# Layer 1 attention: the exponentials of both half banks in one operation

## The diff under test

A beat's two exponentials of 128x512 become one of 128x1024 over both halves of S2, which waits for both products and adds 2 to `exp_done` when it ends. The waits of TensorE are unchanged in the text: product j of beat s waits for `exp_done` at 2s + j - 1.

```diff
@@ -1670,9 +1670,8 @@
                 at = 4 * n + kt
                 if i % 2 == 0:
                     wait(act, pv_done, at - SLICES + 1)
-                for j in range(2):
-                    act.wait_ge(s2_ready, 2 * s + j + 1)
-                    act.activation(PT[:, at % SLICES, 2 * hp + j, :], S2[:, j, :], ACT.Exp, scale=HP ** -0.5).then_inc(exp_done, 1)
+                act.wait_ge(s2_ready, 2 * s + 2)
+                act.activation(PT[:, at % SLICES, 2 * hp:2 * hp + 2, :], S2[:, :, :], ACT.Exp, scale=HP ** -0.5).then_inc(exp_done, 2)
```

## The program it belongs to

```python
def _L1_xattn_ref(query, context, Wq, bq, Wkv, bkv, Wout, bout):
    ...
    scores = jnp.einsum('bhid,bhjd->bhij', q, k) * SCALE
    attn = jax.nn.softmax(scores, axis=-1)
    out = jnp.einsum('bhij,bhjd->bhid', attn, v)
    out = jnp.transpose(out, (0, 2, 1, 3)).reshape(B, LQ, H * D)
    return out @ Wout + bout
...
x = x + _L0_xattn_ref(...)
x = x + _L0_ffn_ref(...)
x = x + _L1_xattn_ref(...)
x = x + _L1_ffn_ref(...)
```

## Baseline

| what | value |
|---|---|
| median of 3 runs | 1360.05 us (1356.23 to 1360.28) |
| profiled execution, its own time | 1361.4 us |
| span of the profiled execution | 1359.7 us |
| TensorE matmul busy | 1171.7 us (86%) |
| VectorE busy | 735.9 us (54%) |
| ScalarE busy | 535.9 us (39%) |
| first and last start of the exponentials changed | 713.5 and 1008.5 us |
| from 713 to 1010 us: PE, DVE, ACT busy | 267.73, 185.42, 163.88 us |
| ScalarE idle before these exponentials, until scores came | 86.7 us, 84 times |
| TensorE's weight loads for these scores, idle until an exponential | 15.3 us, 51 times |

### One profiled run, no edit

How to read it: one execution, slowest core, us unless ns; L and a number is a source line. 1 busy time by engine, 2 the same in 40 slices (tenths; PEclk the granted TensorE clock), 3 DMA queues, 4 the chain that set the end, 5 groups by cost and what they waited for, 6 DMA issues and landing times. The chain is left out here.

```text
span 1359.7 us, 20546 instructions
## 1 busy us (share of the span) xinstructions
PE 1171.7 (86%) x6794; PEld 770.3 (57%) x6795; DVE 735.9 (54%) x1374; ACT 535.9 (39%) x1096; POOL 406.0 (30%) x443
## 2 busy tenths in 40 slices
PE   4789897199999999997558989899986999999987
PEld 1324334199999999997223435344443755555544
DVE  5566733165566456643366755767616634444447
ACT  2176552053345335522405644546551422323210
POOL 4122445342244224400502112110001246666520
PEclk7587765589999999999758987889896899999999
DMA  3510200233224322301542432322107442222243
GB/s 105 186 48 1 78 29 24 74 103 98 93 74 132 96 81 85 113 20 40 173 123 82 147 84 81 92 64 58 31 1 238 169 175 73 75 81 79 70 145 108
DMA packets 82559, 123.44 MB, mean 91 GB/s; under 512 B 17618, under 2 KB 54953, under 8 KB 82226
## 3 DMA queue, kind: packets, MB, share of 16 engines
q1 hardware_dynamic: 72018, 94.92, 22.0%
q0 software_dynamic: 10464, 27.52, 6.4%
HBM read 89.06 MB, written 35.39 MB: 92 GB/s over the span
## 5 line engine op out<-in xcount | busy, mean ns | idle before, releaser
L1779 DVE TENSOR_REDUCE M<-S 128x2 f32<-128x1024 f32 x128 | 153.8, 1220 | 43.1 <-PE S L1390 39.0
L1675 ACT ACTIVATE PT<-S 128x512 f32<-128x512 f32 x256 | 138.8, 594 | 88.6 <-PE S L1414 86.7
L222 POOL TENSOR_TENSOR w12l<-stage,w12h 128x1024 fp32r<-128x1024 f32 x28 | 68.1, 2432 | 200.0 <-ACT w12h L216 199.9
L2055 PE MATMUL pg<-W,hold 128*128 x248 | 121.0, 610 | 2.9 <-ACT hold L2137 1.2
L1198 DVE TENSOR_TENSOR HTm0l<-HFm,HTm0h 128x320 fp32r<-128x320 f32 x128 | 121.7, 951 | 1.0
L1204 DVE TENSOR_TENSOR HFm<-Um,SGm 128x320 f32<-128x320 f32 x128 | 62.3, 487 | 80.2 <-ACT SGm L1167 79.9
L1167 ACT ACTIVATE SGm<-Gm 128x320 f32<-128x320 f32 x128 | 55.9, 437 | 118.1 <-PE Um L1125 117.3
L910 DVE TENSOR_REDUCE M<-S 128x2 f32<-128x1024 f32 x64 | 77.0, 1221 | 31.9 <-PE S L426 31.4
L1138 PE MATMUL Ym<-w3h,HTm0h 128*128 128x256 f32 x320 | 93.3, 292 | 0.0
L1390 PE MATMUL S<-KS,QS 48*128 48x512 f32 x256 | 70.8, 551 | 26.0 <-issue 9.9
L1138 PE MATMUL Ym<-w3h,HTm0l 128*128 128x256 f32 x320 | 90.5, 283 | 0.0
(11 more groups left out here) (273 smaller groups left out, 2491.6 us busy)
## 6 DMA issues: line engine op xcount, KB each, us to landing
stage<-in_W12T SPq DMA_DIRECT2D x32, 512.0 KB, 5.8
stage<-in_W3T SPq DMA_DIRECT2D x16, 512.0 KB, 3.8
W<-in_fc1T SPq DMA_DIRECT2D x2, 3840.0 KB, 24.9
KS<-scrk SPq DMA_DIRECT2D x96, 64.0 KB, 2.2
QS<-scrq SPq DMA_DIRECT2D x96, 64.0 KB, 2.2
W<-yk SPq DMA_DIRECT2D x16, 384.0 KB, 7.9
xs<-zeros POOLq DMA_DIRECT2D x10, 512.0 KB, 4.5
XSm<-xs SPq DMA_DIRECT2D x8, 640.0 KB, 5.0
```

Source lines behind the costliest of these rows:

```text
L222: pool.tensor_tensor(ew.part(1, s, c), ew.stage[:, c % STAGES, :], ew.part(0, s, c).bitcast(F32), ALU.subtract).then_inc(ew.low_done, 1)
L1675: act.activation(PT[:, at % SLICES, 2 * hp + j, :], S2[:, j, :], ACT.Exp, scale=HP ** -0.5).then_inc(exp_done, 1)
L1779: dve.tensor_reduce(M[:, n % 3, at:at + 2 * TPB + 1:2 * TPB], out[:, :, :], AX.X, ALU.max).then_inc(S1.done(("max", c)), 1)
L2055: m = pe.matmul(H[:, c % 2, :], XST[:, c % 2, k, :], W1[:, k, bass.ds(e, 1), :], start=(k == 0), stop=(k == KD - 1))
```

## On the chip

The edit cost 0.86% of the run time.

| | before | after |
|---|---|---|
| median of 10 runs | 1357.29 us (1351.7 to 1360.76) | 1369.46 us (1364.57 to 1371.48) |
| ratio after/before | | 1.0086, 95% interval [1.0067, 1.0104] |
| profiled execution, its own time and span | 1361.4, 1359.7 us | 1368.44, 1366.7 us |
| layer 1's attention, first exponential to last copy of PV | 296.86 us | 305.20 us |
| TensorE's products with S2 and their weight loads, idle until an exponential | 0.3 and 15.3 us | 16.2 and 30.0 us |

The kernel became slower by 0.9%, some 12 us. The two profiled executions show 7.0 us of that, and 8.3 us of loss inside layer 1's attention (the stage from here on), so the stage's loss reaches the end but for 1.3 us.

What follows compares the result with a forecast made beforehand. TensorE was taken to set the pace in layer 1's attention; a 1.95 us loop per beat would cost 1.5 to 4 us a group, about 32 us over 16 groups, all reaching the end: 1391 us, range 1372 to 1418.

Steps and rivals of the forecast that it cites:

- Slower, because the overlap is lost: Layer 1's attention: exponential waits for the second score product, next beat's first product for the whole exponential; slower 93%.
- ScalarE saves little: Layer 1's exponentials: a pair takes 1.08 us, one pass over 1,024 elements should take about 1.04.
- The loop, forecast at 1.95 us: Each attention beat: about 0.06 to weight load, 0.6 to first bank's exponential, 0.25 second bank, 1.04 exponential.
- its term of 0.25 us for the second product: In the beat's loop: 0.25 us added for the second bank, estimated from starts in the rows read.
- the beat that the forecast read: Tail beat before: first score product 992.67, second bank's weights load 993.05, next pair of exponentials 993.20.
- its 32: Layer 1's attention: total loss over 16 groups about 32 us, all of it reaching the kernel's end.
- Groups with projections, output and router were to lose 1.5 to 2 us each: Layer 1's groups with side work: about four short beats each, so a loss of 1.5 to 2 us.
- The forecast's own argument for the other side: Long TensorE side work leaves the loop slack, smaller overhead (0.05 us a beat, 6 us) reaches path: 1354 us; faster 3%.
- Groups without side work were to lose 2.7 us, the last two 3 to 4 each: Layer 1: 8 beats go from 12.85 to 15.6 us; the last two groups, without maxima, lose 3 to 4 each.
- TensorE sets the pace: Layer 1's attention: over 297 us TensorE is busy nearly all the time, while ScalarE idles, mostly for scores.
- The granted clock might fall: More TensorE pauses could lower its granted clock, which widens the range upward; no size given.

Runs made afterwards that it cites:

- late start: Kernel before with one wait changed: both exponentials of a beat wait for both score products, each still releasing its own half of S2; 1365.14 us, ratio 1.0070.
- late release: Kernel before with exponentials starting as before, each after its own product, but both halves of S2 released when the second ends; 1371.19 us, ratio 1.0119.

## Looking back

### Why the prediction went wrong

The main cause of the measured outcome: taking both halves of the score buffer S2 in one exponential ends its double buffering. In this attention a beat is two score products, one into each half of S2, and their exponentials. The merged exponential may start only after the second product, and the next beat's products only after the exponential, so a beat becomes a loop of 0.05 us (exponential's end to weight load), 0.63 (to the next exponential) and 1.02 (exponential): 1.70 us. Before, beats without side work, such as projections or output, took 1.61 us on average, and 1.45 in the last groups, which have no row maxima to compute either. The numbers that show it: with the operation over half the columns, merged start and release unchanged, the kernel took 1346.47 us against 1343.74 for two half-column operations, so the gap of 12.2 us fell to 2.7. With two full operations that both wait for both products, each releasing its own half, it took 1365.14 us (the kernel before in the same session 1355.64); with two operations that start as before and release both halves together, 1371.19.

Point by point:

- **Slower, because the overlap is lost.** It held. The late start and the late release were each tried alone, with two operations of 1.08 us together, and each closes the loop at 1.67 us. Their losses do not add.
- **ScalarE saves little.** It held: 1.024 us against 1.08, forecast 1.04.
- **The loop, forecast at 1.95 us, is 1.70.** This step failed: its term of 0.25 us for the second product was mis-sized. The forecast took 0.6 us from the weight load to the first half's exponential and added the 0.25 to that. From the weight load to the exponential that needs both products is 0.63 us in all, against 0.53 after a first product alone in the beat that the forecast read. When both products are released together they start within 0.01 us of each other and run side by side, so the second adds about 0.1 us. In the beat that the forecast named, the second product's weights loaded 0.38 us after the first's, since it waited for an exponential; that row has no pair released together. By an estimate from the forecast's own counts (four short beats in each of twelve groups, eight in each of the other four), 1.70 in place of 1.95 takes 20 us off its 32. That the 12 left are near the measured 12.2 is partly luck, as the profiled stage lost 8.3.
- **Groups with projections, output and router were to lose 1.5 to 2 us each.** This step failed too. Five of them lost nothing (96.65 us together before, 96.63 after), and all twelve groups but the four of the next point lost 3.1 us together. The forecast's own argument for the other side, that side work leaves the loop slack, was right there; the 0.06 us saved in a beat did not show in these groups either. The forecast counted each short gap between exponentials as a beat that would be stretched. But short gaps there were catching up after a late exponential, and the beat beside them was long (2.29 us, then 1.2). TensorE's own cadence was 1.83 and 1.73 us before and 1.82 and 1.73 after. Behind a long stretch on TensorE both products come together, and the next beat's second product waited for the second exponential in the kernel before as well.
- **Groups without side work were to lose 2.7 us, the last two 3 to 4 each.** The direction held; the losses were 1.0 and 1.1, and 2.0 and 1.1, mostly by the same 1.70 in place of 1.95. With both errors the 32 us became 8.3 in the profiled stage and 12.2 in the medians.
- **TensorE sets the pace.** Only partly. With exponentials over half the columns and nothing else changed in the loop, the kernel before got 0.8% faster. TensorE's busy time in the stage was no proof of its pace: a pair of score products takes 0.50 us side by side, and 0.83 to 0.99 where the second one waits for its exponential and follows the first.
- **The granted clock might fall.** In the stage of the two profiled executions it did not: 0.90 before and 0.92 after, and the three groups where their clocks differ (0.68, 0.84, 0.80 before and 0.85, 0.92, 0.69 after) came out at -3.7, -1.2 and +5.0 us, together +0.07. Over whole executions the mean clock had a median of 0.883 after and, in the later session, 0.895 before (0.876 in the profiled execution of before). So a share of the clock in the 12.2 us is not excluded. The kernel with the late start alone lost 9.5 us at a median of 0.893, so most of such a loss needs no lower clock.

Of the 12.2 us between the medians, 8.3 are located in the traces, and outside the stage the profiled execution of after is 1.3 us shorter. The rest of the difference stands against the two profiled executions' distance from their medians and was not located line by line.

The Trainium skill, "Perfetto Trace Analysis", section "Optimizing Tensor Performance" (Matmuls), says that independent groups of matmuls should rotate through PSUM banks, so that ScalarE's reading of one overlaps the next group's matmuls. Here the trace agrees: with both halves of S2 taken at once, TensorE's idle time before these products, until an exponential, rose from 0.3 to 16.2 us.

### What to carry to other kernels

Before two consumers of a double buffer are merged into one operation, write down the loop that it closes (release, producer, start, operation) from rows that hold each piece, and compare it with the average length of the repeat in each stretch of like work, not with the shortest gap seen. A short gap behind a long one can be catching up, and here it was not lost. Price a second producer from rows in which both are released together: two that run side by side cost little more than one. Where the loop set the pace here, the 0.06 us saved in an operation was worth less than letting its two halves run against their producers.

### What was not expected of the hardware

TensorE's busy time is no measure of its work where two products can run side by side. The stage's 1835 matmuls were busy 259.3 us with the merged exponential and 274.5 us with two exponentials that both wait for both products, at a mean granted clock of 0.92 in both. In the first eight beats without row maxima, at a granted clock of 1.00, the two kernels take about the same time (13.62 and 13.47 us), but TensorE is busy 9.20 and 12.28 us of it, for 84 and 85 matmuls. With the merged exponential all pairs of score products start within 0.01 us and share their 0.50 us; with the other, 53 of 128 pairs start over 0.2 us apart. There the kernel lost 9.5 us, though only 1.3 us of idle time ahead of these products is put down to an exponential (16.2 with the merged one): a part of the wait hides in busy time.

An exponential that needs both products of such a pair starts 0.62 to 0.65 us after their first weight load in the beats where the loop sets the pace, while one that needs a single product starts 0.53 to 0.60 after its load. The second product costs its consumer about 0.1 us or less, though 512 more columns are written.
